# Denominators spread over the second layer's loop, and a stacked first product for four more filter groups

**Profiler page.** One profiled execution on the slowest core, in us unless ns is written; L12 is line 12 of the kernel. 1 busy time (PEld: TensorE's weight loads), 2 busy tenths in 40 slices (PEclk: granted clock), 3 DMA queues, 4 the chain that ended last, 5 costly groups with the idle time before them and its releaser, 6 DMA issues. The chain is left out here.

```text
span 951.7 us, 13733 instructions
## 1 busy us (share of the span) xinstructions
PE 902.1 (95%) x5068; PEld 716.2 (75%) x5068; DVE 659.3 (69%) x1400; ACT 459.0 (48%) x861; POOL 193.5 (20%) x146
## 2 busy tenths in 40 slices
PE   4899997999996999999998899999999999999997
PEld 3666786788875788888876488888888888888873
DVE  8889984887876999999996665555555555555335
ACT  6435333565555777778774143333333333333321
POOL 2000002444462466666760000000000000000000
PEclk9979998999999999999999899999999999999999
DMA  8114222000002434543430200000000000030000
GB/s 289 46 46 147 97 98 101 18 9 17 10 1 89 122 116 128 187 156 114 119 110 21 81 23 12 12 12 12 12 11 12 12 12 12 12 143 1 1 1 22
DMA packets 28139, 58.12 MB, mean 61 GB/s; under 512 B 4420, under 2 KB 5028, under 8 KB 26920
## 3 DMA queue, kind: packets, MB, share of 16 engines
q1 hardware_dynamic: 28072, 57.24, 18.2%
HBM read 39.91 MB, written 17.32 MB: 60 GB/s over the span
## 5 line engine op out<-in xcount | busy, mean ns | idle before, releaser
L825 PE MATMUL PS<-MSG,EN 128*128 128x512 f32 x512 | 203.4, 397 | 5.2 <-DVE MSG L1719 4.1
L826 PE MATMUL PS<-MSG,EN 128*128 128x512 f32 x512 | 200.4, 391 | 0.0
L825 PEld LDWEIGHTS PS<-MSG,EN 128*128 128x128 f32 x512 | 96.6, 189 | 33.1 <-DVE MSG L1719 8.9
L775 ACT ACTIVATE MSG<-U 128x512 fp32r<-128x512 f32 x64 | 40.5, 633 | 156.1 <-DVE U L1828 156.1
L826 PEld LDWEIGHTS PS<-MSG,EN 128*128 128x128 f32 x512 | 96.7, 189 | 19.6 <-issue 0.2
L1823 DVE TENSOR_TENSOR HT<-U,HT 128x512 fp32r<-128x512 f32 x64 | 44.3, 692 | 96.0 <-ACT U L778 96.0
L1823 DVE TENSOR_TENSOR MSG<-U,MSG 128x512 fp32r<-128x512 f32 x64 | 44.3, 693 | 82.9 <-ACT U L778 82.9
L1205 PE MATMUL PS<-W2S,HT 128*128 128x512 f32 x256 | 99.6, 389 | 0.0
L1206 PE MATMUL PS<-W2S,HT 128*128 128x512 f32 x256 | 99.6, 389 | 0.0
L1207 PE MATMUL PS<-W2S,HT 128*128 128x512 f32 x256 | 99.6, 389 | 0.0
L483 POOL TENSOR_SCALAR ST<-src_row,node_col 128x512 fp32r<-128x512 uint8 x32 | 52.5, 1653 | 200.1 <-PE PS L989 135.0
(11 more groups left out here) (317 smaller groups left out, 1822.3 us busy)
## 6 DMA issues: line engine op xcount, KB each, us to landing
WN<-l_filter_w SPq DMA_DIRECT2D x64, 256.0 KB, 2.7
l_filter_w<-WN SPq DMA_DIRECT2D x32, 256.0 KB, 2.0
l_filter_w<-HT SPq DMA_DIRECT2D x32, 256.0 KB, 2.0
L<-in_ea64T SPq DMA_DIRECT2D x32, 128.0 KB, 2.7
EA<-in_ea20T SPq DMA_DIRECT2D x16, 192.0 KB, 2.5
LW<-in_L_W1ab SPq DMA_DIRECT2D x1, 2048.0 KB, 8.1
WN<-in_L_W SPq DMA_DIRECT2D x2, 1024.0 KB, 5.3
LW<-in_L_W SPq DMA_DIRECT2D x1, 2048.0 KB, 9.3
```

Of the source, the lines that this page charges most:

```text
L775: act.activation(hi, x, ACT.Mish).then_inc(sem(f"l3{kind}_hi"), 1)
L825: pe.matmul(o, lhsT, hi, start=start, stop=False, skip_group_check=skip)
L826: return pe.matmul(o, lhsT, lo, start=False, stop=stop, skip_group_check=skip)
```

**Old kernel.**

| | us |
|---|---|
| time, median of 3 (lowest, highest) | 952.15 (951.34, 952.59) |
| profiled execution, its own time | 953.53 |
| span of the profile | 951.7 |

**Task.**

```python
# second layer
e = jax.nn.leaky_relu(e_src + e_dst, NEG_SLOPE)
e = e * (1.0 + et_emb[edge_type])
e = e * edge_weight[:, None]
e_max = jnp.zeros((n, h_), x.dtype).at[dst].max(e)
e = jnp.exp(e - e_max[dst])
e_sum = jnp.zeros((n, h_), x.dtype).at[dst].add(e)
alpha = e / (e_sum[dst] + 1e-10)
msg = h_src * alpha[:, :, None]
out = jnp.zeros((n, h_, d_), x.dtype).at[dst].add(msg).reshape(n, h_ * d_)
...
# third layer: the filter, per edge
h = shifted_softplus(f_ij @ Wf1 + bf1)          # f_ij: 8192 x 20, Wf1: 20 x 128
W = (h @ Wf2 + bf2) * rcut_ij[:, None]          # Wf2: 128 x 768
```

**Modification.** The denominators' 128 products no longer stand ahead of the loop: from tile 16 on, each of 16 loop steps does the products of four tiles. The split of the exponentials into three parts is cut into five operations of VectorE, done at tiles 4, 6, 8, 12 and 14, and the sum and reciprocal of the denominators move to tile 34. The first gather waits for the shifted logits instead of the exponentials, and ScalarE makes the loop's first one-hots ahead of the exponential. Filter tiles 30 and 31 move from behind the lookup of the maxima to ahead of it. The first filter product of groups 4 to 7 becomes the one-pass stacked form; GpSimd rounds the features and subtracts, and does the weights' split too, which VectorE did before. GpSimd begins after the first block of digits is written, since its buffer shares memory with a table that is in use until then.

```diff
--- before.py
+++ after.py
@@ -46,13 +46,15 @@
 DIGIT = 8
 NDIG = 32 // DIGIT
 NQ = 16
+DEN_TILE = 16
 QT = 16
 NB = T // QT
 PART = 32
 KP = 8
+KS = 4
 KT = 10
 FILTER_A = (0, 0, 0, 1, 3, 5, 7, 10, 12)
-FILTER_R = (12, 14, 15, 17, 19, 20, 22, 24, 25, 27, 30, 32)
+FILTER_R = (12, 14, 15, 17, 19, 20, 22, 24, 25, 27, 32)
 
 
 def gnn_stack(nc, d, out, layers=4):
@@ -370,6 +372,8 @@
 
                 if g >= KP + 2:
                     sp.wait_ge(sem("f_x"), g - KP - 1)
+                elif g >= KS + 2:
+                    sp.wait_ge(sem("f_x_early"), g - KS - 1)
                 elif g >= 2:
                     sp.wait_ge(sem("f_h_ps"), g - 1)
                 sp.dma_start(fT[:, g % 2], d["ea20T"][:, g * GE:(g + 1) * GE]).then_inc(sem(f"in_rbf{g % 2}"), 16)
@@ -491,6 +495,23 @@
                              (W1sv[:, 1, 1], c * Y0), (W2sv[:], 1.0 / float(np.sqrt(F)))):
                 pool.tensor_scalar(w, w, scale, None, ALU.mult).then_inc(sem("l2_scaled"), 1)
 
+            low_rows, mid_rows = slice(2 * PART, 3 * PART), slice(PART, 2 * PART)
+            pool.wait_ge(sem("fills"), 3)
+            pool.wait_ge(sem("l2_scaled"), 5)
+            pool.tensor_copy(Wf1s, Wf1[:]).then_inc(sem("f_wf1"), 1)
+            pool.wait_ge(sem("f_wf1"), 1)
+            pool.tensor_tensor(Wf1s[low_rows], Wf1[low_rows], f(Wf1s[low_rows]), ALU.subtract).then_inc(sem("f_wf1"), 1)
+            pool.wait_ge(sem("f_wf1"), 2)
+            pool.wait_ge(sem("l1b_digits"), 1)
+            for g in range(KS, KP):
+                pool.wait_ge(sem(f"in_rbf{g % 2}"), 16 * (g // 2 + 1))
+                pool.wait_ge(sem("f_h_ps"), g - 1)
+                pool.tensor_copy(EB[0:3 * PART, g % 2], fT[:, g % 2]).then_inc(sem("f_x_copy"), 1)
+                pool.wait_ge(sem("f_x_copy"), g - KS + 1)
+                pool.tensor_tensor(EB[mid_rows, g % 2], fT[mid_rows, g % 2], f(EB[mid_rows, g % 2]),
+                                   ALU.subtract).then_inc(sem("f_x_early"), 1)
+                pool.wait_ge(sem("f_x_early"), g - KS + 1)
+
             if layers > 1:
 
                 def sources(g, b, wait):
@@ -640,10 +661,6 @@
                         if t % G == G - 1 and t // G + 2 < KP:
                             filter_soft(t // G + 2)
                     act.preload_act_table_set("natural_log_exp_and_others")
-                act.wait_ge(sem("l1_shift"), 1)
-                act.activation(L[:], L[:], ACT.Exp).then_inc(sem("l1_p"), 1)
-                act.preload_act_table_set("softplus")
-
                 def onehots_E(g, b, free):
 
                     if free:
@@ -667,8 +684,10 @@
                             (filter_softplus, filter_shift, filter_high)[soft_step(t)[1]](soft_step(t)[0])
                         if j == 1 and not (last and b == 1):
                             onehots_E(g + 1, 1 - b, not (first and b == 0))
-                act.wait_ge(sem("l1_mg_ps"), 1)
                 onehots_E(0, 0, False)
+                act.wait_ge(sem("l1_shift"), 1)
+                act.activation(L[:], L[:], ACT.Exp).then_inc(sem("l1_p"), 1)
+                act.preload_act_table_set("softplus")
                 group(0, 0, True, False)
                 group(0, 1, False, False)
                 for i in range(1, NG // 2 - 1):
@@ -892,8 +911,11 @@
 
                 if g:
                     pe.wait_ge(sem("f_y"), g)
-                if g >= KP:
-                    pe.wait_ge(sem("f_x"), g - KP + 1)
+                if g >= KS:
+                    if g >= KP:
+                        pe.wait_ge(sem("f_x"), g - KP + 1)
+                    else:
+                        pe.wait_ge(sem("f_x_early"), g - KS + 1)
                     pe.matmul(hidden_bank(g), Wf1s, EB[0:3 * PART, g % 2], start=True, stop=True).then_inc(sem("f_h_ps"), 1)
                     return
                 pe.wait_ge(sem(f"in_rbf{g % 2}"), 16 * (g // 2 + 1))
@@ -1006,7 +1028,6 @@
                 pe.wait_ge(sem("l1_mx"), 1)
                 to_edges(lambda t: spot((5, 6, 0, 1)[t // 16], t % 16),
                          MX[:].rearrange("p n a b -> p n (a b)")).then_inc(sem("l1_mg_ps"), 1)
-                filter_tiles(FILTER_R[10], FILTER_R[11])
 
                 def gather(t, b, j, free):
                     if free:
@@ -1015,20 +1036,21 @@
                         m = both(bank(4 + j % 2), ST[:, b, h, j * P:(j + 1) * P], TAB[:, 0, 0, h], TAB[:, 0, 1, h],
                                  h == 0, h == 1)
                     m.then_inc(sem("l1_hs_ps"), 1)
+
+                def den_part(n):
+
+                    for t in range(n * G, n * G + G):
+                        for h in range(NH):
+                            o = bank(2 + h)[:, 0:2 * 3 * HD]
+                            m = pe.matmul(o, EN16[:, t, h * P:(h + 1) * P], spread(o, fl(P24[:, t])),
+                                          start=t == 0, stop=t == T - 1)
+                    if n == NG - 1:
+                        m.then_inc(sem("l1_den"), 1)
                 pe.wait_ge(sem("f_ev"), KP * G)
-                pe.wait_ge(sem("l1_p"), 1)
                 pe.wait_ge(sem("l1_tab"), 1)
                 pe.wait_ge(sem("l1_st"), 1)
+                pe.wait_ge(sem("l1_shift"), 1)
                 gather(0, 0, 0, False)
-
-
-                pe.wait_ge(sem("l1_p24"), 1)
-                for t in range(T):
-                    for h in range(NH):
-                        o = bank(2 + h)[:, 0:2 * 3 * HD]
-                        m = pe.matmul(o, EN16[:, t, h * P:(h + 1) * P], spread(o, fl(P24[:, t])),
-                                      start=t == 0, stop=t == T - 1)
-                m.then_inc(sem("l1_den"), 1)
 
                 def scatter(t, g, b, j, start, stop):
                     pe.wait_ge(sem("l1_lo"), t + 1)
@@ -1053,6 +1075,10 @@
                             scatter(t - 1, g if j else g - 1, b if j else 1 - b, (j - 1) % G, begin and j == 1, False)
                         if loop_group(t) is not None:
                             filter_hidden(loop_group(t))
+                        if DEN_TILE <= t < DEN_TILE + NG:
+                            if t == DEN_TILE:
+                                pe.wait_ge(sem("l1_p24"), 1)
+                            den_part(t - DEN_TILE)
                 group(0, 0, True, False)
                 group(0, 1, False, False)
                 for i in range(1, NG // 2 - 1):
@@ -1611,7 +1637,19 @@
                 chain(last)
                 tt(L[:], L[:], active, ALU.subtract).then_inc(sem("l1_shift"), 1)
                 dve.wait_ge(sem("l1_p"), 1)
-                split3(lambda k: P24[:, :, k], L[:], active).then_inc(sem("l1_p24"), 1)
+
+                def p_split(n):
+
+                    if n == 0:
+                        chain(cp(P24[:, :, 0], L[:]))
+                    elif n == 1:
+                        chain(tt(active, L[:], P24[:, :, 0], ALU.subtract))
+                    elif n == 2:
+                        chain(cp(P24[:, :, 1], active))
+                    elif n == 3:
+                        chain(tt(active, active, P24[:, :, 1], ALU.subtract))
+                    else:
+                        cp(P24[:, :, 2], active).then_inc(sem("l1_p24"), 1)
 
                 def message(t, b, j, wait):
                     q = j % 2
@@ -1647,9 +1685,11 @@
                             low(t - 1, (j - 1) % 2)
                         if low_group(t) is not None:
                             filter_low(low_group(t))
-                        if t == 13:
+                        if t in (4, 6, 8, 12, 14):
+                            p_split((4, 6, 8, 12, 14).index(t))
+                        if t == DEN_TILE + NG + 2:
                             denominators()
-                        if t == 15:
+                        if t == DEN_TILE + NG + 4:
                             dve.wait_ge(sem("in_l1_affine"), 32)
                             chain(with_beta(V[:, 2]))
                         if t % 8 in (2, 3):
@@ -1666,9 +1706,6 @@
                     q = slice(PART, 2 * PART)
                     dve.wait_ge(sem("f_xh"), g - KP + 1)
                     tt(EB[q, g % 2], fT[q, g % 2], f(EB[q, g % 2]), ALU.subtract).then_inc(sem("f_x"), 1)
-                dve.wait_ge(sem("fills"), 3)
-                chain(cp(Wf1s, Wf1[:]))
-                chain(tt(Wf1s[2 * PART:3 * PART], Wf1[2 * PART:3 * PART], f(Wf1s[2 * PART:3 * PART]), ALU.subtract))
                 group(0, 0, True, False)
                 group(0, 1, False, False)
                 for i in range(1, NG // 2 - 1):
```

**Forecast.** Bound by TensorE in order with handovers, and by a serial chain at the loop's entry. Terms -8.9 + 0.7 + 4.5 + 0.5 - 2.4 + 3.6, given as -3.1 us, less 1 us taken back: 950.1 us, range 946.8 to 953.2.

**Effect.** The edit hardly moved the run time (+0.33%).

The kernel takes 956.23 us (median of 8 runs, 954.43 to 956.97) against 952.18 us before (8 runs, 951.34 to 953.58). The ratio is 1.0033 with a 95% interval of 1.0024 to 1.0042: slower by 3.1 us (2.3 to 4.0). The profiled execution took 955.1 us, with a span of 953.3 us.

What follows compares the result with a forecast made beforehand.

Steps and rivals of the forecast that it cites:

- six terms: Changes summed over entry, filter and loop: -8.9 + 0.7 + 4.5 + 0.5 - 2.4 + 3.6, given as -3.1 us.
- took back 1 us for the clock: Loop start: 1 us added back because the idle entry may leave the first loop tiles on the lower clock.
- Entry of the loop: Second layer's message loop: first scatter at 159.1 us instead of 168.01, so 8.9 us less.
- The chain behind the shifted logits: Loop entry: exponential, message, 1.28 us table load, rounding, low part, from logits at 155.5 us to first scatter at 159.1.
- Filter tiles moved ahead: Before the maxima's lookup: two filter tiles moved there delay the first scatter by 0.7 us.
- Denominators and splits in the loop: Message loop: 128 denominator products with operand switches cost 4.5 us on full TensorE, five VectorE split operations 0.5 us.
- The five split operations: Message loop: five operations splitting the exponentials on VectorE, which has slack, add 0.5 us.
- One-pass products for groups 5 to 7: Filter: a product of 0.23 us replaces a two-pass one holding TensorE 1.05 us, 2.4 us less in all.
- GpSimd, forecast +3.6: Filter, group 4: its product, ahead of the digit sums, waits for GpSimd's copy and subtraction, about 4 us; charged 3.6.
- VectorE's 0.8 us to spare: Digit sums: VectorE reaches them with 0.8 us to spare, set against GpSimd's about 4 us for group 4.
- The slower ending that the prediction named: GpSimd, contending with VectorE, takes 6 to 7 us for group 4; lowered clock 3 us at loop start; about 954.5 us.

**Why the prediction was wrong.**

The main cause of the 3.1 us is GpSimd's preparation of features, which holds VectorE up at the start of the digit search. From the first digits to the reading of the first sums, VectorE needs 11.07 us instead of 6.87. The kernel before with this GpSimd work added, the features that it prepares read by no product and TensorE's waits as they were, needs the same 11.07 us there and is 6.0 us slower in all (ratio 1.0063, 1.0048 to 1.0078). The filter's half of the change alone is 4.2 us slower (1.0044, 1.0028 to 1.0060); the denominators' half alone shows no difference (1.0007, 0.9996 to 1.0017).

The prediction said 950.1 us, 2 us faster, by a sum of six terms that it gave as -3.1 us, and took back 1 us for the clock. The six terms add up to -2.0 us, so its own terms give 951.2 us: 1.1 us of the miss is a slip of addition. No single term carries the rest. Term by term:

- **Entry of the loop, forecast -8.9 us, measured -6.8.** From the reduction of the maxima's lookup to the first scatter, the trace has 8.67 us instead of 15.46. The chain behind the shifted logits was put at 3.6 us and took 5.71. It was followed along VectorE and ScalarE, and TensorE's own part was left out: the first gather waited until 158.31 us for GpSimd's one-hots, and the 12 gather products ahead of the first scatter took 5.1 us, since they start 0.43 us apart at a granted clock of 0.50. At the 0.23 us apart that they had at a clock of 1.00, in the run with two filter tiles left behind the lookup, they would take about 2.8 us, an estimate. The sum set 1 us aside for the clock, so 1.1 us of the miss is left.
- **Filter tiles moved ahead, forecast +0.7, measured +0.7.** With the denominators' half alone, first sums to reductions take 57.65 us instead of 56.96. The move also leaves TensorE idle for 3.6 us behind the lookup, in which the clock fell. With the denominators' half alone and the tiles left behind the lookup, the clock stayed at 1.00 and the shifted logits came 0.7 us sooner after the first digits, but the exponential started 1.96 us after the logits instead of 0.04, behind ScalarE's own table load and one-hots. The kernel took 951.51 us instead of 952.91 (ratios to before 0.9992 and 1.0007, whose intervals overlap).
- **Denominators and splits in the loop, forecast +5.0, measured +5.5.** Fourteen of the 16 steps take 2.14 us instead of 1.81 and two 2.36 instead of 2.13, which is 5.1 us, where the prediction had 4.5 for the products. The five split operations, put at 0.5 us, left the pace of the loop's first tiles as it was, within 0.03 us a step, so VectorE had the slack. The sum and reciprocal of the denominators, with a small operation moved along, cost about 0.9 us of pace at their new place and 0.5 us at the old one; the prediction had no term for this.
- **One-pass products for groups 5 to 7, forecast -2.4, measured -2.4.** Between the first sums and the reductions the filter's half alone has 55.22 us, and the kernel with GpSimd's work but two-pass products has 57.62.
- **GpSimd, forecast +3.6, measured +4.9.** This is the step that failed in kind. The prediction charged TensorE's wait for group 4 and took VectorE's operations as unchanged. By that path the cost would have been less than it said: the copy and the subtraction for group 4 took 2.6 us and not 4, and the digit sums began 4.14 us after the first digits instead of 0.75, of which VectorE's 0.8 us to spare leave 2.6 us. (The 4 us and the 0.8 us that the prediction names make 3.2, not 3.6.) The wait is there, 5.26 us, but it is hidden behind VectorE's own delay of 4.20 us, which GpSimd causes by running at all; group 7's features, later, add 0.66 us (57.62 instead of 56.96). With group 4 left plain, TensorE waits for no features, and VectorE's stretch is still 9.72 us.

The measured terms add up to -6.8 + 0.7 + 5.5 - 2.4 + 4.9 = +1.9 us; from the first digits to the end of the loop the trace has 199.16 us instead of 197.16. GpSimd's split of the weights at 18 us lengthens VectorE's one-hots of the first layer too: the operation behind them starts at 31.92 us instead of 31.61, and at 31.96 to 32.08 in all five other kernels with that split. That makes 2.3 us, the lower end of the measured 2.3 to 4.0. What the rest is, if it is there, stays open. Single traces can't show it: between 49 and 60 us the granted clock was at 0.50 for 10.2 us in three of the seven traces, whose first digits came at 88.7 to 89.3 us, and for 6.8 us in the other four, with first digits at 87.7 to 88.5; and from the end of the loop to the end of the kernel the seven took between 664.4 and 666.6 us (665.9 before, 666.5 after). Neither was tested.

The Trainium skill describes such a mechanism, in "SBUF — State Buffer", section "Who interferes with whom": VectorE and GpSimd share one pair of ports, which an instruction holds to its end while the other engine is blocked; VectorE takes it for copies, casts and scalar operations in their two-port modes, and its reading side for operations with two inputs in SBUF. The four blocks of digits and the five operations behind them are of these kinds, and the trace agrees: an operation of 0.42 us, started 0.12 us behind a GpSimd subtraction, ended 0.28 us after it, 1.49 us long. The runs show that VectorE's operations last longer while GpSimd's run; that the ports are the reason no run here isolates. The slower ending that the prediction named had contention in it (6 to 7 us for group 4, 954.5 us in all), but as a slower GpSimd, where it was VectorE that paid.

**What to carry to other kernels.**

Before work goes to an idle GpSimd, look at what VectorE does in the same stretch, and charge a good part of the work's time to VectorE (here 4.2 of 6.8 us), above all where VectorE and not GpSimd sets the pace. Work moved from a serial entry into a full loop is worth only the difference: the loop grew by 5.5 us for an entry shortened by 6.8 us. When a gap filler is moved, price what the gap then does to the clock, and each engine's own queue ahead of the first result: here TensorE's 12 gather products, and ScalarE's table load and one-hots ahead of the exponential. Add the terms up a second time.

**What the runs showed of the hardware.**

- GpSimd's copy of 96x512 f32 took 0.95 us beside VectorE's digit blocks and 0.68 us beside its extraction; its subtraction on 32 partitions by 512 took 1.58 and 1.32 us, longer than the copy on 96. Six such operations, 6.8 us of GpSimd time, cost VectorE 4.2 us.
- GpSimd's one-hots (a comparison of uint8 indices with a scalar, about 1.64 us each) lengthen some of VectorE's operations and not others. At the loop's entry of the kernel before they ran from 152.72 to 159.08 us, and the first subtraction of the split (L1491) took 1.05 us beside them. In the loop of the kernel after, the same subtraction (L1646) ran almost without them and took 0.69.

```profile
157.69 1.05 DVE L1491 TENSOR_TENSOR U<-L,TAB 128x512 f32<-128x512 f32 x1
```

```profile
172.56 0.69 DVE L1646 TENSOR_TENSOR U<-L,TAB 128x512 f32<-128x512 f32 x1
```

- The subtraction of the loop's messages, which has two SBUF inputs as well, doesn't pay: its 64 instances took 675 to 758 ns, about half of them beside such one-hots, as before (681 to 761 ns). By the Trainium skill, "SBUF — State Buffer", section "Who interferes with whom", a two-input operation of VectorE contends with a GpSimd instruction that reads SBUF, so both subtractions should. The measurement decides: it agrees for the one and shows nothing of the kind on VectorE's side for the other. What sets them apart was not tested.
- Eight bf16 products of 48 columns between f32 products cost 0.33 us per step. Of this 0.21 us pass until the next f32 product starts, and 0.08 us more between that one and the one behind it (0.31 instead of 0.23).
- TensorE's granted clock was at 0.50 after 3.6 us of idle time at the loop's entry and stayed at 1.00 after 1.64 us (one trace with the tiles ahead of the lookup and one with them behind it).
